# Perceiver block on eight cores: the order of the first loads, of the four query chunks, and the engine that pairs the second query chunk

## The edit

- Loads: the query weight goes ahead of the second 512 rows of x. The constants' first load takes two more columns (the parity columns `par_of`, moved next to the identity); the second load of constants goes behind the first mask. The first mask (four batches, 1,024 columns) is loaded in two column halves with a semaphore each.
- Queries: TensorE computes chunks (0,0), (0,1), then (1,0) ahead of the first key unit, and (1,1) ahead of the first scores. ScalarE's evictions follow that order.
- VectorE pairs query chunk 0 in two parts at other places, splits the second context half ahead of the first key eviction, and turns the first mask into values half by half, the second half only behind the fourth key or value eviction.
- GpSimd waits for the first mask half to be turned before its split of the second context half, and then pairs query chunk 1 of the first set, which VectorE did.

```diff
--- before.py
+++ after.py
@@ -71,7 +71,7 @@
 WIN_SPLIT = 2 * NC * WIN_PIECES
 BIAS_AT = {DUOS - 4: (0, 1, 2), DUOS - 3: (3, 4), DUOS - 2: (5, 6, 7)}
 
-C_ID, C_I2, C_BLK, C_CM, C_AM, C_HS = 0, 128, 192, 200, 456, 458
+C_ID, C_AM, C_I2, C_BLK, C_CM, C_HS = 0, 128, 130, 194, 202, 458
 C_END = C_HS + NC * H
 
 V_BQ, V_BK, V_BV, V_CW, V_CB, V_D, V_QG = 0, 2, 4, 6, 22, 26, 30
@@ -540,6 +540,12 @@
                 for half in range(2):
                     sp.dma_start(msk_b[s % 2][S * half:S * half + S, :].bitcast(I32), mask_tail[s]).then_inc(msk_in[s % 2], 16)
 
+            def load_mask_half(n, done):
+
+                cols = slice(HALF * n, HALF * n + HALF)
+                for half in range(2):
+                    sp.dma_start(msk_b[0][S * half:S * half + S, cols].bitcast(I32), mask_tail[0][:, cols]).then_inc(done, 16)
+
             def load_head(k):
 
                 sp.wait_ge(w3_split, WIN_SPLIT)
@@ -549,17 +555,18 @@
 
             load_rows(0)
             load_rows(1)
-            sp.dma_start(ident, consts[:, C_ID:C_ID + P]).then_inc(ident_in, 16)
+            sp.dma_start(cst[:, 0:C_I2], consts[:, 0:C_I2]).then_inc(ident_in, 16)
             sp.dma_start(vec[:, :], vecs).then_inc(ident_in, 16)
+            load_weight(wq_s, wq, wq_in)
             load_rows(2)
             load_rows(3)
-            load_weight(wq_s, wq, wq_in)
             load_weight(wk_s, wk, wk_in)
             load_context(0, 0)
-            sp.dma_start(cst[:, P:], consts[:, P:]).then_inc(cst_in, 16)
             load_weight(wv_s, wv, wv_in)
             load_context(0, 1)
-            load_mask(0)
+            load_mask_half(0, msk_in[0])
+            load_mask_half(1, msk_in[1])
+            sp.dma_start(cst[:, C_I2:], consts[:, C_I2:]).then_inc(cst_in, 16)
             load_mask(1)
             for s_, w in ((win_s, winT), (wout_s, woutT)):
                 sp.dma_start(s_, w.rearrange("(c p) n -> p c n", p=P)).then_inc(w3_in, 16)
@@ -629,7 +636,6 @@
             begin_usual(pool, "gpsimd", head)
             pool.memset(own_inv[:, 0:P], 0.0).then_inc(warm_ready, 1)
             pool.wait_ge(ident_in, 32)
-            pool.wait_ge(cst_in, 16)
 
             def context_low(s, h):
 
@@ -639,18 +645,18 @@
             def pair_queries(s, c):
 
                 pool.wait_ge(q_ready, NC * (SB * s // (B // 2)) + c + 1)
-                done = 6 * (NC * (s - 1) + c)
+                step, done = (qp_first, 4) if s == 0 else (qp_ready, 6 * (NC * (s - 1) + c))
                 q = QF[:, c, SB * S * s:SB * S * (s + 1)].rearrange("p (b q) -> p b q", b=SB)
                 high, low = ([t[:, c, SB * s:SB * s + SB, a, :] for a in range(2)] for t in (QPH, QPL))
                 own = [par_of[:, a:a + 1].unsqueeze(1).broadcast_to([P, SB, S]) for a in range(2)]
                 for a in range(2):
-                    pool.tensor_tensor(high[a], q, own[a], ALU.mult).then_inc(qp_ready, 1)
+                    pool.tensor_tensor(high[a], q, own[a], ALU.mult).then_inc(step, 1)
                 for a in range(2):
-                    pool.wait_ge(qp_ready, done + a + 1)
-                    pool.tensor_tensor(low[a], q, high[a].bitcast(F32), ALU.subtract).then_inc(qp_ready, 1)
+                    pool.wait_ge(step, done + a + 1)
+                    pool.tensor_tensor(low[a], q, high[a].bitcast(F32), ALU.subtract).then_inc(step, 1)
                 for a in range(2):
-                    pool.wait_ge(qp_ready, done + 2 + a + 1)
-                    pool.tensor_tensor(low[a], low[a].bitcast(F32), own[a], ALU.mult).then_inc(qp_ready, 1)
+                    pool.wait_ge(step, done + 2 + a + 1)
+                    pool.tensor_tensor(low[a], low[a].bitcast(F32), own[a], ALU.mult).then_inc(step, 1)
 
             def split_input_weight(p):
 
@@ -661,7 +667,7 @@
 
             def mask_values(s):
 
-                pool.wait_ge(msk_in[s % 2], 32 * (s // 2 + 1))
+                pool.wait_ge(msk_in[s % 2], 32 * (s // 2 + 1 + s % 2))
                 for j in range(SB):
                     m = msk_b[s % 2][:, TAIL * j:TAIL * j + TAIL]
                     pool.tensor_scalar(m, m.bitcast(I32), 0.0, BIG, ALU.is_equal, ALU.mult).then_inc(msk_ready, 1)
@@ -687,7 +693,10 @@
                                    rinv[d % 2].rearrange("p b g -> p (b g)").unsqueeze(2).broadcast_to([P, 2 * PG, 32]),
                                    pairsel.rearrange("p (g m) -> p g m", g=2 * PG), ALU.mult).then_inc(rl_ready, 1)
 
+            pool.wait_ge(msk_ready, 1)
             context_low(0, 1)
+            pair_queries(0, 1)
+            pool.wait_ge(cst_in, 16)
             for d in range(DUOS):
                 s, i = d // (GS // 2), d % (GS // 2)
 
@@ -902,18 +911,18 @@
             ln_evac(0, 0)
             ln_evac(0, 1)
             inverse_std(0, 4, 2, 3)
+            act.wait_ge(eps_ready, 3)
+            queries(0, 0)
             inverse_std(0, 6, 2, 4)
             weight_high(wkh, wk_s, wk_in)
-            act.wait_ge(eps_ready, 3)
-            queries(0, 0)
+            queries(0, 1)
             ln_evac(0, 2)
             ln_evac(0, 3)
-            queries(0, 1)
             weight_high(wvh, wv_s, wv_in)
+            queries(1, 0)
             key_high(0)
-            queries(1, 0)
+            queries(1, 1)
             exp(0)
-            queries(1, 1)
             key_high(2)
             key_high(4)
             for g in range(GROUPS):
@@ -1241,22 +1250,26 @@
                 dve.wait_ge(w_high, k + 1)
                 dve.tensor_tensor(lo[:, :, :], w, hi[:, :, :].bitcast(F32), ALU.subtract).then_inc(w_split, 1)
 
+            q_first = QF[:, 0, 0:SB * S].rearrange("p (b q) -> p b q", b=SB)
+            high, low = ([t[:, 0, 0:SB, a, :] for a in range(2)] for t in (QPH, QPL))
+
+            def pair_high():
+
+                dve.wait_ge(q_ready, 1)
+                for a in range(2):
+                    dve.tensor_scalar(high[a], q_first, par_of[:, a:a + 1], None, ALU.mult).then_inc(qp_first, 1)
+
+            pair_high()
             context_high(0, 0)
             weight_low(0)
             dve.wait_ge(ch_ready, 1)
             dve.tensor_tensor(cl[0][:, :, :], ctx_t[0], ch[0][:, :, :].bitcast(F32), ALU.subtract).then_inc(cl_ready, 1)
-            dve.wait_ge(cst_in, 16)
-
-            def pair_queries(c):
-
-                dve.wait_ge(q_ready, c + 1)
-                q = QF[:, c, 0:SB * S].rearrange("p (b q) -> p b q", b=SB)
-                high, low = ([t[:, c, 0:SB, a, :] for a in range(2)] for t in (QPH, QPL))
+
+            def pair_low():
+
                 for a in range(2):
-                    dve.tensor_scalar(high[a], q, par_of[:, a:a + 1], None, ALU.mult).then_inc(qp_first, 1)
-                for a in range(2):
-                    dve.wait_ge(qp_first, 4 * c + a + 1)
-                    dve.scalar_tensor_tensor(low[a], q, par_of[:, a:a + 1], high[a].bitcast(F32), ALU.mult, ALU.subtract
+                    dve.wait_ge(qp_first, a + 1)
+                    dve.scalar_tensor_tensor(low[a], q_first, par_of[:, a:a + 1], high[a].bitcast(F32), ALU.mult, ALU.subtract
                                              ).then_inc(qp_first, 1)
 
             def kv_evac(v):
@@ -1278,8 +1291,10 @@
 
                 s, c, j = group(g)
                 dve.wait_ge(s_mm, g // 2 + 1)
+                if g == 2:
+                    dve.wait_ge(msk_ready, 2)
                 if g % GS == 0:
-                    dve.wait_ge(msk_ready, s + 1 if s < 2 else 2 + SB * (s - 1))
+                    dve.wait_ge(msk_ready, (1, 3)[s] if s < 2 else 3 + SB * (s - 1))
 
                 wait(dve, t_mm, 2 * (g - 1))
                 dve.memset(gate[:, g % 2:g % 2 + 1], 0.0)
@@ -1328,9 +1343,15 @@
                 for t in (2 * s, 2 * s + 1):
                     ln_aggregate(1, t)
 
+            def mask_first(n, loads):
+
+                dve.wait_ge(msk_in[n], 32 * loads)
+                m = msk_b[0][:, HALF * n:HALF * n + HALF]
+                dve.tensor_scalar(m, m.bitcast(I32), 0.0, BIG, ALU.is_equal, ALU.mult).then_inc(msk_ready, 1)
+
             def mask_values(s):
 
-                dve.wait_ge(msk_in[s % 2], 32 * (s // 2 + 1))
+                dve.wait_ge(msk_in[s % 2], 32 * (s // 2 + 1 + s % 2))
                 dve.tensor_scalar(msk_b[s % 2], msk_b[s % 2].bitcast(I32), 0.0, BIG, ALU.is_equal, ALU.mult).then_inc(msk_ready, 1)
 
             def join_head(k):
@@ -1356,17 +1377,17 @@
                 dve.wait_ge(bad_mm, 1)
                 dve.tensor_copy(flag[:, :], ps_bad).then_inc(flag_ready, 1)
 
-            pair_queries(0)
+            pair_low()
             weight_low(1)
+            context_high(0, 1)
             kv_evac(0)
-            context_high(0, 1)
-            mask_values(0)
+            mask_first(0, 1)
             masked(0)
             kv_evac(1)
             masked(1)
-            pair_queries(1)
             kv_evac(2)
             kv_evac(3)
+            mask_first(1, 2)
             kv_evac(4)
             context_high(1, 0)
```

(2 more changed lines are left out.)

## What the kernel has to compute

```
def layernorm(x): return (x - mean(x)) / sqrt(var(x) + 1e-5)

# cross_attention(query, key, value, mask)
Q, K, V = (proj(t, w, b) for each of q, k, v)            # 256 -> 16 heads of 16
scores = einsum('bhqd,bhkd->bhqk', Q, K) / sqrt(16)
scores = where(mask == 0, -1e9, scores)
x1 = softmax(scores) @ V, merged, @ wo + bo

x = x + cross_attention(layernorm(x), ctx, ctx, mask)   # x (16, 64, 256), ctx (16, 1024, 256), 16 heads of 16
x = x + state_space_block(layernorm(x))                 # in-projection to 2 x 512, conv of 4 taps, scan over 16 states
x = x + guided_self_attention(layernorm(x))             # two masked softmaxes, the mask from cosine similarity to a guide
```

## Baseline

| | us |
|---|---|
| median of 3 runs | 225.03 (224.22 to 226.07) |
| the profiled execution's own time | 225.42 |
| its span on the slowest core (core 7) | 223.6 |
| spans of the eight cores | 220.7 to 223.6 |
| TensorE matmuls busy | 206.0 (92% of the span) |
| VectorE busy | 175.7 (79%) |
| ScalarE busy | 156.2 (70%) |
| GpSimd busy | 107.3 (48%) |
| granted TensorE clock, mean of core 7 | 0.992 |

### Its profile

One profiled execution on the slowest core, in us unless ns is written; L12 is line 12 of the kernel. 1 busy time (PEld: TensorE's weight loads), 2 busy tenths in 40 slices (PEclk: granted clock), 3 DMA queues, 4 the chain that ended last, 5 costly groups with the idle time before them and its releaser, 6 DMA issues.

```text
span 223.6 us, 5647 instructions; the slowest of 8 cores (220.7 to 223.6 us)
## 1 busy us (share of the span) xinstructions
PE 206.0 (92%) x2052; PEld 162.9 (73%) x2052; DVE 175.7 (79%) x570; ACT 156.2 (70%) x436; POOL 107.3 (48%) x143
## 2 busy tenths in 40 slices
PE   1878979999999999999999989989999989999975
PEld 1744657888888888888888878768856755585952
DVE  1568869897988889989998978898798798520783
ACT  2354439988999889988899998556998642255040
POOL 0000308997899671995620454272694157270040
PEclk9999999999999999999999999999999999999988
DMA  5599992105071037221120000022000000000000
GB/s 120 119 310 244 319 267 48 62 4 170 18 197 45 4 103 229 70 73 27 47 72 3 3 3 1 1 60 85 0 3 0 0 0 0 3 0 3 0 1 23
DMA packets 8018, 15.31 MB, mean 68 GB/s; under 512 B 1456, under 2 KB 4912, under 8 KB 7984
## 3 DMA queue, kind: packets, MB, share of 16 engines
q1 hardware_dynamic: 7984, 14.89, 23.6%
HBM read 14.75 MB, written 0.13 MB: 67 GB/s over the span
## 4 chain that ended last, share of the span: by engine, by line
PE 68%; DVE 11%; ACT 6%; DMA 5%; SPq 4%; issue 3%; POOL 1%; POOLq 0%; DVEq 0%
PE psT L1802 10%; PE psOK L1620 9%; PE psOK L1628 7%; PE psOK L1816 6%; DMA arena<-mask_tail 5%; PE psOK L1920 5%; PE psS L1786 5%; PE psS L1920 4%; ACT arena L890 3%; PE psT L2016 3%; PE psT L1920 3%; PE psOK L1837 2%; PE psOK L1824 2%; PE psOK L2016 2%; DVE arena L1287 2%
## 5 line engine op out<-in xcount | busy, mean ns | idle before, releaser
L890 ACT ACTIVATE arena<-arena 128x256 f32<-128x256 f32 x112 | 55.5, 502 | 0.7 <-DVE arena L1287 0.7
L1287 DVE CUSTOM_DVE_ANT_0 arena<-psS,arena 128x256 f32<-128x256 f32 x128 | 46.6, 420 | 3.9 <-issue 3.9
L898 ACT COPY arena<-psT 128x512 f32<-128x512 f32 x64 | 33.8, 581 | 2.0 <-PE psT L1802 1.5
L1802 PE MATMUL psT<-cst,arena 128*128 128x128 f32 x256 | 33.4, 273 | 0.9 <-ACT arena L898 0.9
L637 POOL TENSOR_TENSOR cl<-arena,ch 128x1024 fp32r<-128x1024 f32 x7 | 16.8, 2395 | 35.1 <-DVE ch L1237 35.1
L1802 PEld LDWEIGHTS psT<-cst,arena 128*128 128x128 f32 x256 | 29.2, 140 | 3.9 <-ACT arena L898 1.6
L686 POOL TENSOR_TENSOR arena<-arena,cst 128x256 f32<-128x256 f32 x16 | 9.9, 620 | 33.2 <-DVE arena L1293 33.0
L890 ACT ACTIVATION_READ_ACCUMULATOR arena<-arena 128x1 f32 x112 | 21.7, 194 | 0.0
L1628 PE MATMUL psOK<-wvh,ch 128*128 128x256 f32 x64 | 19.5, 304 | 0.1
L883 ACT ACTIVATE KH<-psOK,vec 128x512 fp32r<-128x512 f32 x16 | 11.0, 688 | 11.2 <-PE psOK L1620 11.2
L1628 PE MATMUL psOK<-wvh,cl 128*128 128x256 f32 x64 | 18.1, 283 | 0.0
(11 more groups left out here) (270 smaller groups left out, 520.6 us busy)
## 6 DMA issues: line engine op xcount, KB each, us to landing
arena<-ctx_tail SPq DMA_DIRECT2D x8, 512.0 KB, 6.0
win_then_head<-mask_head SPq DMA_DIRECT2D x8, 384.0 KB, 3.5
arena<-mask_tail SPq DMA_DIRECT2D x8, 256.0 KB, 7.0
X<-x SPq DMA_DIRECT2D x4, 256.0 KB, 4.5
win_then_head<-winT SPq DMA_DIRECT2D x1, 1024.0 KB, 13.3
arena<-wqkv SPq DMA_DIRECT2D x1, 768.0 KB, 4.2
late_weights<-woutT SPq DMA_DIRECT2D x1, 512.0 KB, 15.4
arena<-wq SPq DMA_DIRECT2D x1, 256.0 KB, 5.1
```

Of the source, the lines that this page charges most:

```text
L890: act.activation(SM[g % 2][:, k, :], SM[g % 2][:, k, :], ACT.Exp, bias=least(g, k), scale=-1.0, accum_out=sums[:, g % 4, k:k + 1]).then_in ...
L898: act.copy(PT[g % 2][:, 2 * h:2 * h + 2].rearrange("p k t q -> p (k t q)"), psT[h][:, :]).then_inc(pt_ready, 1)
L1287: dve.tensor_tensor_reduce(SM[g % 2][:, k, :], ps_s[k][:, TAIL * (g % 2):TAIL * (g % 2) + TAIL], msk_b[s % 2][:, TAIL * j:TAIL * j + TAIL] ...
L1802: mm = pe.transpose(psT[h][:, col:col + P], SM[g % 2][:, k, P * t:P * t + P], ident)
```

## Expected

TensorE was taken to bound the kernel from about 31 us; VectorE frees 2.2 + 1.3 = 3.5 us, but GpSimd's split limits the gain to about 2.5 us, giving 222.6 us, range 221.2 to 225.0.

## On the chip

The edit cost 6.3% of the run time.

The changed kernel takes 239.57 us, median of 4 runs (238.96 to 242.81), against 224.88 us (224.22 to 226.07, 4 runs): a ratio of 1.0629, 95% interval 1.0551 to 1.0707. It is slower by 6.3%.

The account below looks back on a forecast made before the run.

Parts of the forecast that it names:

- TensorE bounds the kernel from about 31 us on: From about 31 us; matmuls busy 59.83 of 60 us between 60 and 120 us, so start savings reach the end nearly whole.
- Masking starts earlier, the pairing leaves VectorE, and the next key unit (the third) starts about 2.5 us earlier: Late start: masking near 22.8 us instead of 25.0, 3.5 us freed on VectorE, key unit near 28.1 us instead of 30.65.
- GpSimd's split, now chained to the mask, limits TensorE: Second context half: 2.37 us split behind the turned half mask ends near 24.9 us, so TensorE can't use all 3.5 us.
- The two first chunks start some 1.5 us earlier, and another query chunk fills the gap ahead of the first keys: Start of TensorE's work: first two query chunks about 1.5 us earlier; another fills the 1.10 us gap, paying for the order.
- The gain is about 2.5 us, 222.6 us in all: Whole kernel: about 2.5 us saved, 222.6 us; chances faster by over 1% 0.48, within 1% 0.47, slower by over 1% 0.05.
- The strongest way to a slower kernel that was named: GpSimd's split and pairing come so late that the third key unit waits 3 us longer: about 226.5 us.

## Looking back

### Why the prediction was wrong: the granted clock fell, and the sum took it as fixed

**The main cause.** The change puts the first two float32 query chunks back to back, 3.67 us of 512-column matmuls on real data, shortly after the warm-up. 0.3 to 1.4 us behind them the granted TensorE clock fell from 1.00 to 0.81 on four of the eight cores and stayed there for about 159 us. These cores took 236.8 to 237.1 us where the other four took 220.4 to 221.2 in the same execution: 16 us. A matmul stretched 1.12 times (273 to 305 ns, the transposes) loses 159 x (1 - 1/1.12) = 17 us by an estimate from these rows, which accounts for the loss.

The fall isn't new, only its frequency is: the kernel before also has it, in 10 of 31 executions. With the two chunks back to back it came in 12 of 13 (4 of 4 of the changed kernel, 6 of 6 of the kernel before with this one call swapped, median 239.81 us, and 2 of 3 of the changed kernel with the query weight loaded late). In the changed kernel, with the transposes put back between the chunks, among which TensorE idled 1.6 us, it came in none of 6 (223.78 us), and with 0.84 us of pause between the chunks in none of 10 (224.56 us). The cause is shown from both sides. Why some cores with the same pair keep their clock isn't.

**TensorE bounds the kernel from about 31 us on, so what the start saves should reach the end.** The first half is right, and it is what made the loss large: a kernel bound by TensorE over 130 us pays for a slower clock all the way. The step that failed is the silent one behind it, that matmuls cost after the change what they cost before. The transposes of the probabilities took 305 ns each on the slowed cores, against 273 on an undisturbed core and in the kernel before. The profile before shows a clock of 1.00 from 3 to 200 us on every core, so nothing in its rows warned of it; but the order of the first chunks was a change in what TensorE does at the start, and the prediction priced only its length.

**Masking starts earlier, the pairing leaves VectorE, and the next key unit (the third) starts about 2.5 us earlier.** Right in mechanism, a little small: on core 1, which kept its clock in both, the unit started at 27.09 us instead of 30.06, and its wait of 1.67 us for the key eviction was gone. That core's span shrank by 2.8 us. The first mask half was turned in 0.42 us, where 0.5 to 0.9 had been estimated, and masking began at 22.1 us, where 22.8 had been.

**GpSimd's split, now chained to the mask, limits TensorE.** Right: on core 1 it ended at 23.8 us and TensorE waited 0.17 us for it. It was forecast to end near 24.9.

**The two first chunks start some 1.5 us earlier, and another query chunk fills the gap ahead of the first keys.** The first part was read from one core, the one that waited longest for the query weight, 2.29 us. The others idled 0.82 to 1.55 us there. The first chunk started at 11.4 us before and 11.2 us after, mean of the eight cores (10.81 to 12.46, and 10.59 to 12.26). The filling came out: on core 1 the wait of 1.30 us for the low part of the context was gone, and the first key unit started at 17.52 us instead of 17.28, with one more query chunk of 1.95 us done, though 0.87 us of waiting stand ahead of that chunk.

**The gain is about 2.5 us, 222.6 us in all.** Without the fall that would about have held, as far as one execution shows: with the query weight loaded late again and the pair kept, one of three kept its clock and took 222.79 us; the other two took 239.6 and 239.7. Among the undisturbed cores of the changed kernel the slowest took 221.2 us, against 223.6 before, a gain of 2.4 us. So some 2 us were won and 16 lost.

**The strongest way to a slower kernel that was named**, GpSimd's chained work making the third unit wait, 226.5 us, didn't occur. The slower outcome came from a part that was counted only as time saved: the two first chunks, moved together.

**Rivals.** The early load of the query weight and the rest of the change don't explain it: with them kept and the transposes between the chunks, no core fell in 6 executions. Unbroken busy time doesn't either: with the pause filled by matmuls of 128 columns on zeros TensorE was busy for more than 5 us, and in 10 executions nothing fell.
**What stays open.** With the transposes put back between the first two chunks, the second and third followed each other without a break from 15.1 us on, behind 1.6 us of waiting and transposes, and that was harmless at full clock in 6 of 6 runs. Delaying the first pair to about 14 us was harmless too, but that kernel had its clock at half on seven cores in the profile and so proves nothing. Whether it is the time since the start, the alignment of the cores, or the ramp from zeros to real data, wasn't told apart. Nor was it whether real data, the 512 columns or both make the pair harmful.

### What to carry to other kernels

Before filling a wait on TensorE at the start of a program on eight cores, look at what comes to stand together: wide float32 matmuls on real data hard on the warm-up can cost the granted clock for most of the kernel, here 16 us for a fill worth about 1 us (222.79 us with it in the one execution whose clock held, 223.78 us without it). Read the granted clock by core and by stage first, and if it falls, try a short pause between the first wide groups (0.84 us was enough here; transposes without idle time still left 10 falls in 31); then compare the clocks over many executions, not one. An idea that only shortens waits of TensorE should be priced with the clock as a term that can change.

### What the runs showed of the hardware that was not expected

- The slowdown under a granted clock of 0.81 isn't the same for all matmuls. A float32 query chunk goes from 1.88 to 2.27 us (1.21 times, close to 1/0.81 = 1.23). A key unit's matmuls start every 0.23 us on core 1 and every 0.26 us on core 7 (1.13 times). So part of a key unit's pace doesn't follow the clock.
- The fall comes in pairs of cores: (2,3) and (6,7) in the profiled run, (4,5) alone in that of the kernel before with the two chunks together. In all 22 executions on record in which it came, the cores were whole pairs of (0,1), (2,3), (4,5), (6,7).
- The kernel before stood at the edge already: its clock fell in 10 of 31 executions. With the pause of 0.84 us, or zeros in its place, it fell in none of 20. The pause bought no time in the stated median, and yet the kernel was steady in these executions.
- With TensorE made to wait for the last normalized rows, idle stretches of 2.6 to 4.7 us ahead of the pair brought the clock to 0.50 on seven of eight cores, and the pair then took 5.3 to 6.75 us instead of 3.67. The eighth core idled 3.64 us and kept 1.00.
- The whole first mask took VectorE 1.87 us in the kernel before (core 7), beside GpSimd's split, and each half of it 0.42 us in the changed kernel (core 1), with GpSimd idle. The Trainium skill, "SBUF — State Buffer", section "Who interferes with whom", says that a `tensor_scalar` of VectorE can run in a mode that needs the port pair shared with GpSimd, and that whoever issues first holds the pair for its whole instruction. The rows fit: GpSimd ran until 24.42 us, the mask from 23.11 to 24.98. That VectorE stood still until GpSimd was done isn't shown by them.
